# Graph attention, first layer: adjacency read by source quarters and transposed on VectorE, zeros masked through ScalarE and GpSimd, one head without outer product

**Trace summary.** How to read it: one execution, slowest core, us unless ns; L and a number is a source line. 1 busy time by engine, 2 the same in 40 slices (tenths; PEclk the granted TensorE clock), 3 DMA queues, 4 the chain that set the end, 5 groups by cost and what they waited for, 6 DMA issues and landing times. The chain is left out here.

```text
span 5743.0 us, 87810 instructions
## 1 busy us (share of the span) xinstructions
PE 5456.3 (95%) x29264; PEld 2735.3 (48%) x29264; DVE 4651.5 (81%) x3988; ACT 3451.9 (60%) x5003; POOL 2413.2 (42%) x2448
## 2 busy tenths in 40 slices
PE   5899999999999999999999999985999999999998
PEld 4233223232232322322323223324888888888887
DVE  5889889898898898988989889764777777777775
ACT  2667667676676766766767667752444444444443
POOL 1656566565565665655656556550000000000000
PEclk8899999999999999999999999997999999999999
DMA  5544444444444444444444444229988888888883
GB/s 194 190 151 165 149 151 164 151 153 159 151 163 149 147 169 138 173 140 152 163 151 149 164 155 163 89 52 159 184 159 162 164 159 162 165 161 159 162 165 72
DMA packets 476492, 879.51 MB, mean 153 GB/s; under 512 B 24768, under 2 KB 336704, under 8 KB 475968
## 3 DMA queue, kind: packets, MB, share of 16 engines
q1 hardware_dynamic: 475968, 873.07, 57.5%
HBM read 856.03 MB, written 16.91 MB: 152 GB/s over the span
## 5 line engine op out<-in xcount | busy, mean ns | idle before, releaser
L924 ACT ACTIVATE l_W<-l_ab,fac_t 128x512 f32<-128x512 f32 x3072 | 1995.0, 712 | 1079.8 <-PE l_den L1013 1023.9
L761 DVE SCALAR_TENSOR_TENSOR l_W<-l_W,l_gT 128x2048 f32<-128x2048 f32 x1024 | 2325.9, 2278 | 66.9 <-POOL l_W L851 41.4
L1011 PE MATMUL l_acc<-l_W,V 128*64 128x512 f32 x8192 | 2009.1, 612 | 69.4 <-DVE l_W L761 69.2
L1272 PE MATMUL l_acc<-l_x,l_w 128*128 128x257 f32 x8192 | 1782.0, 380 | 66.1 <-DMA l_x<-x_dram 57.3
L1272 PEld LDWEIGHTS l_acc<-l_x,l_w 128*128 128x128 f32 x8192 | 1556.7, 190 | 291.3 <-issue 59.5
L1238 ACT ACTIVATE l_w<-l_at,neg_bound,sq 128x512 f32<-128x512 f32 x1024 | 777.2, 806 | 1009.2 <-PE l_acc L1272 978.4
L851 POOL TENSOR_SCALAR l_W<-l_ab,fac_t 128x512 f32<-128x512 f32 x1024 | 775.1, 757 | 1397.6 <-PE l_den L1013 1269.5
L857 POOL TENSOR_TENSOR adj_ring<-adj_ring,l_hide 128x1024 f32<-128x1024 f32 x512 | 1236.7, 2415 | 5.4 <-DVE l_hide L769 5.4
L1013 PE MATMUL l_den<-l_W,fac_z 128*32 128x512 f32 x8192 | 1094.4, 606 | 0.0
L1176 DVE SCALAR_TENSOR_TENSOR l_w<-l_at,l_w 128x1024 f32<-128x1024 f32 x512 | 623.6, 1218 | 481.6 <-ACT l_w L1238 481.6
L1011 PEld LDWEIGHTS l_acc<-l_W,V 128*64 128x64 f32 x8192 | 500.8, 137 | 842.2 <-issue 751.9
(11 more groups left out here) (93 smaller groups left out, 988.0 us busy)
## 6 DMA issues: line engine op xcount, KB each, us to landing
adj_ring<-in_adj_dram SPq DMA_DIRECT2D x128, 2048.0 KB, 7.8
adj_ring<-in_adj_dram SPq DMA_DIRECT2D x512, 512.0 KB, 9.0
l_mx_in<-in_adj_dram SPq DMA_DIRECT2D x480, 512.0 KB, 3.7
f_first<-in_adj_dram SPq DMA_DIRECT2D x32, 512.0 KB, 4.6
l_ab<-a_dram SPq DMA_DIRECT2D x64, 256.0 KB, 5.2
f_x_in<-in_x_dram SPq DMA_DIRECT2D x16, 512.0 KB, 5.2
E<-in_x_dram SPq DMA_DIRECT2D x64, 128.0 KB, 3.2
x_dram<-l_y SPq DMA_DIRECT2D x64, 128.0 KB, 3.6
```

The source lines that it names most:

```text
L761: dve.scalar_tensor_tensor(out=w, in0=w, scalar=1.0, in1=gT[c % RING][:, :].unsqueeze(1).to_broadcast([P, H, SUP]), op0=ALU.max, op1=ALU.m ...
L924: last = act.activation(W[:, c % RING, h, :], ab[:, h, :], ACT.Copy, scale=F.t[:, c, h:h + 1])
L1011: pe.matmul(acc[h // 2][half, :], V[:, c, h, :], W[:, c % RING, h, :], start=(c == 0), stop=(c == T - 1))
L1272: mm = pe.matmul(acc[b][it][:, 0:D + 1], w[:, g % RING, h * SUP + it * P:h * SUP + (it + 1) * P], X1[:, c, :], start=(c == 0), stop=(c == ...
```

**Timings so far.**

| | before |
|---|---|
| median of 3 runs | 5745.78 us (5744.81 to 5748.1) |
| the profiled execution's own time, and its span | 5744.64 us, 5743.0 us |
| TensorE matmul busy | 5456.3 us, 95% |
| VectorE busy | 4651.5 us, 81% |
| ScalarE busy | 3451.9 us, 60% |
| GpSimd busy | 2413.2 us, 42% |
| first layer's matmuls, first to last | 168.4 to 3858.4 us |
| VectorE, row maximum in layer 0 (480 operations) | 580.8 us |
| VectorE, finding zeros in layer 0 (512 operations) | 369.6 us |

**Computes.**

```
# layer 0: four heads of 64
Wh = x @ W                                   # [n, 4, 64]
e  = leaky_relu(e_i[:, None] + e_j[None, :], 0.2) + adj    # masked where adj == 0
x  = layernorm(x + elu(softmax(e, axis=1) @ Wh))
# layer 1
logits = adj * (x @ H_v)[None, :]            # masked where adj == 0
x  = layernorm(x + softmax(logits, axis=1) @ x)
```

**Change tried.** The first layer now reads adj in the second layer's windows, once. Of each pair of chunks ScalarE makes |adj| x 1e37 into a side buffer and exp(adj - m) in place, with its row sums; GpSimd clamps the side buffer to at most 0.0625 and multiplies it into the exponential, so that zeros of adj become 0. VectorE transposes the pair into PSUM by 32 x 32 blocks. TensorE's transposes are gone. One maximum for all rows takes the place of the row maxima; it starts from the first 512 rows' and is raised once a block from the sums, by way of a round through DRAM and a logarithm. ScalarE makes two outer products, GpSimd one; for the fourth head VectorE takes max(a, 1/t) with 1/t as a scalar, with another scaling of the values, times exp(adj). The tables of x, the values and the factors are laid out by source quarters, and the guard has more terms.

```diff
+HUGE = 1.0e37
+SHOWN = 0.0625
+HA = 2
+HD = 3
+U_LIMIT = 1.0e10
...
+            def load(s, k):
+                gate(sp, turned, s * PAIRS + WP * (k - RING + 1), sp_passed)
+                load_window(sp, R, adj, (s + k // NW) * SUP, k % NW, R.loaded0)
...
+            def spread_top(s):
+                gate(sp, top_made, s + 1, sp_passed)
+                sp.dma_start(sh.top_dram.rearrange("o p -> p o"), top[:, :]).then_inc(top_stored, 16)
+                gate(sp, top_stored, s * 16 + 16, sp_passed)
+                sp.dma_start(tops[:, :], sh.top_dram.to_broadcast([P, P])).then_inc(tops_loaded, 16)
...
+                    if h == HD:
+                        gate(sp, a_taken, s, sp_passed)
+                    elif h >= HA:
                         gate(sp, at_pool, s * T, sp_passed)
...
+            def turn(s, g):
+                need(dve, g_made, s * PAIRS + (g + 1))
+                need(dve, w_made, s * T + 2 * (g - 1))
+                dve.transpose(gT[g % 2][:, :, :].rearrange("p h (b i) -> p b h i", b=WB),
+                              win[:, g // WP % RING, :, g % WP * 64:(g % WP + 1) * 64].rearrange("p b (h i) -> p b h i", h=2)
+                              ).then_inc(turned, 1)
+
             def weigh(s, c):
+                if c == 0:
+                    dve.drain()
+                    need(dve, ab_loaded[HD], s * 16 + 16)
+                    dve.tensor_copy(ab[:, HD, :], a_next[:, :]).then_inc(a_taken, 1)
+                    dve.drain()
                 need(dve, at_act, s * T + (c + 1))
                 need(dve, at_pool, s * T + (c + 1))
-                need(dve, gt_made, s * T + (c + 1))
-                w = W[:, c % RING, :, :]
-                dve.scalar_tensor_tensor(out=w, in0=w, scalar=1.0,
-                                         in1=gT[c % RING][:, :].unsqueeze(1).to_broadcast([P, H, SUP]),
+                need(dve, turned, s * PAIRS + (c // 2 + 1))
...
+                g = gT[c // 2 % 2][:, c % 2, :]
+                w = W[:, c % RING, 0:HD, :]
+                dve.scalar_tensor_tensor(out=w, in0=w, scalar=1.0, in1=g.unsqueeze(1).to_broadcast([P, HD, SUP]),
+                                         op0=ALU.max, op1=ALU.mult)
+                dve.scalar_tensor_tensor(out=W[:, c % RING, HD, :], in0=ab[:, HD, :], scalar=F.t[:, c, HD:H], in1=g,
                                          op0=ALU.max, op1=ALU.mult).then_inc(w_made, 1)
...
-            def hide_zeros(s, g, it):
-                n = s * (NGR * IT) + (g * IT + it)
-                need(dve, adj_loaded[g % RING], s * 32 + 16 * (g // RING + 1))
-                need(dve, hidden, n - 1)
-                dve.tensor_scalar(hide[:, it % 2, :], G[:, g % RING, it, :], 0.0, HIDDEN,
-                                  ALU.is_equal, ALU.mult).then_inc(hide_made, 1)
-
-            def row_max(s, m):
-                need(dve, mx_loaded[m % 2], (s - 1) * (NMX * 8) + 16 * (m // 2 + 1))
-                dve.reduce_max(mx_part[:, m:m + 1], mx_in[:, m % 2, :], AX.X).then_inc(mx_read, 1)
-
-            def finish_max(s, parts):
-                dve.drain()
-                dve.tensor_reduce(mx4[:, :], parts, AX.X, ALU.max)
-                dve.drain()
-                need(dve, nm_taken, s)
-                dve.tensor_scalar(nm_next[:, :], mx4[:, :], 0.0, -1.0, ALU.max, ALU.mult).then_inc(nm_made, 1)
-                dve.drain()
-                dve.tensor_tensor(out=sh.low[:, :], in0=sh.low[:, :], in1=nm_next[:, :], op=ALU.min)
+            def take_top(s):
+                need(dve, exp_made, s * PAIRS + TOP_AT + AHEAD + 1)
+                dve.reduce_max(top[:, :], F.sums[:, :], AX.X).then_inc(top_made, 1)
+
+            def grow(s):
+                need(dve, tops_loaded, s * 16 + 16)
+                dve.reduce_max(grown[:, :], tops[:, :], AX.X)
+                dve.drain()
+                dve.tensor_scalar(grown[:, :], grown[:, :], 1.0, None, ALU.max).then_inc(grown_made, 1)
...
             def body(s, first, last):
                 for c in range(T):
+                    g = c // 2 + 1
+                    if c == 2 * TOP_AT:
+                        take_top(s)
+                    if c % 2 == 0 and g < PAIRS:
+                        turn(s, g)
+                    elif c % 2 == 0 and not last:
+                        turn(s + 1, 0)
...
-                pool.tensor_scalar(W[:, c % RING, H - 1, :], ab[:, H - 1, :], F.t[:, c, H - 1:H], 0.0,
-                                   ALU.mult, ALU.add).then_inc(at_pool, 1)
-
-            def hide_add(s, g, it):
-                n = s * (NGR * IT) + (g * IT + it)
-                need(pool, hide_made, n + 1)
-                pool.tensor_tensor(out=G[:, g % RING, it, :], in0=G[:, g % RING, it, :], in1=hide[:, it % 2, :],
-                                   op=ALU.add).then_inc(hidden, 1)
+                for h in range(HA, HD):
+                    last = pool.tensor_scalar(W[:, c % RING, h, :], ab[:, h, :], F.t[:, c, h:h + 1], 0.0, ALU.mult, ALU.add)
+                last.then_inc(at_pool, 1)
+
+            def mask(s, g):
+                gate(pool, exp_made, s * PAIRS + (g + 1), pool_passed)
+                part = win[:, g // WP % RING, :, g % WP * 64:(g % WP + 1) * 64]
+                pool.tensor_scalar(shown[:, g % 2, :, :], shown[:, g % 2, :, :], SHOWN, 0.0, ALU.min, ALU.max)
+                pool.drain()
+                pool.tensor_tensor(out=part, in0=part, in1=shown[:, g % 2, :, :], op=ALU.mult).then_inc(g_made, 1)
...
+                    g = c // 2 + AHEAD - 1
+                    if c % 2 == 0 and g < PAIRS:
+                        mask(s, g)
+                    elif c % 2 == 0 and not last:
+                        mask(s + 1, g - PAIRS)
...
-                for h in range(H - 1):
+                for h in range(HA):
                     if c == 0:
                         need(act, ab_loaded[h], s * 16 + 16)
                     last = act.activation(W[:, c % RING, h, :], ab[:, h, :], ACT.Copy, scale=F.t[:, c, h:h + 1])
-                    if c == T - 1 and h < H - 2:
+                    if c == T - 1 and h < HA - 1:
                         last.then_inc(ab_used, 1)
                 last.then_inc(at_act, 1)
 
-            def exponentiate(s, g, it):
-                n = s * (NGR * IT) + (g * IT + it)
-                need(act, hidden, n + 1)
-                act.activation(G[:, g % RING, it, :], G[:, g % RING, it, :], ACT.Exp, bias=nm[:, it:it + 1], scale=1.0
-                               ).then_inc(g_made, 1)
-
-            def take_max(s):
-                need(act, g_made, s * (NGR * IT))
-                need(act, nm_made, s + 1)
-                act.activation(nm[:, :], nm_next[:, :], ACT.Copy).then_inc(nm_taken, 1)
+            def exponentiate(s, g):
+                if g % WP == 0:
+                    k = g // WP
+                    need(act, window_loaded[k % RING], s * (NW // RING * 16 * Q) + 16 * Q * (k // RING + 1))
+                need(act, g_made, s * PAIRS + (g - 1))
+                if g == TOP_AT + AHEAD + 1:
+                    need(act, top_made, s + 1)
+                part = win[:, g // WP % RING, :, g % WP * 64:(g % WP + 1) * 64]
+                act.activation(shown[:, g % 2, :, :], part, ACT.Abs, scale=HUGE)
+                act.activation(part, part, ACT.Exp, bias=nm[:, 0:1], scale=1.0, accum_out=F.sums[:, g:g + 1]).then_inc(exp_made, 1)
+
+            def raise_max(s):
+                need(act, grown_made, s + 1)
+                act.activation(log_grown[:, :], grown[:, :], ACT.Ln)
+                act.drain()
+                act.activation(nm[:, :], log_grown[:, :], ACT.Identity, bias=nm[:, 0:1], scale=-1.0)
...
-            def turn(s, c):
-                if c % CG == 0:
-                    need(pe, g_made, s * (NGR * IT) + (c // CG + 1) * IT)
-                need(pe, w_made, s * T + (c - RING + 1))
-                for it in range(IT):
-                    last = pe.transpose(gT[c % RING][:, it * P:(it + 1) * P],
-                                        G[:, c // CG % RING, it, (c % CG) * P:(c % CG + 1) * P], sh.ident[:, :])
-                last.then_inc(gt_made, 1)
...
-                    turn_ahead(s, c + 3, last)
```

More of the change, by code:

```diff
@@ L148, in _ @@
                     sp.wait_ge(x_used, u * 2 + (k + 1))
-                    sp.dma_start(X[:, k, :, :],
-                                 x[bass.ds((u * U + k * XB) * P, XB * P), :].rearrange("(t p) d -> p t d", p=P)
-                                 ).then_inc(x_loaded[k], 16)
+                    for q in range(parts):
+                        rows = P // parts
+                        sp.dma_start(X[q * rows:(q + 1) * rows, k, :, :],
+                                     x[bass.ds((u * U + k * XB) * rows + q * QW, XB * rows), :].rearrange("(t p) d -> p t d", p=rows)
+                                     ).then_inc(x_loaded[k], 16)
                     if adj is not None:
@@ L506 @@
 IT = SUP // P
-CG = 8
-NGR = T // CG
 RING = 4
-MXQ = 1024
-NMX = IT * (N // MXQ)
 Q = 4
```

(152 more changed lines are left out.)

65 lines of the change are left out of this document (32 added, 33 removed).

**Effect.** Run time went down by 3.2%.

The changed kernel takes 5562.01 us (median of 4 runs, 5558.87 to 5565.14) against 5745.3 us: a ratio of 0.968, 95% interval 0.9664 to 0.9697. It is faster by 183 us. The forecast gain was 395 us, and 5,562 lies above the range of 5,230 to 5,530.

A forecast was written before the change was run, and what follows sets the result against it. VectorE was to bound the first layer, just above TensorE, at 3.2 us a chunk with waiting; second layer unchanged. 5,746 - 440 (gain) + 45 (filling, maximum, guard) = 5,351 us; predicted 5,350 us, range 5,230 to 5,530.

The forecast's parts named there:

- TensorE's transposes leave the limiting engine: First layer, TensorE: four transposes a chunk go, 44.2 us plus 3.3 us idle of a 240 us window, leaving 2.92 us a chunk.
- VectorE becomes the limit at 3.0 to 3.1 us a chunk: First layer: VectorE's weighing, fourth head's operation, half a transpose and closing work sum to 3.0 to 3.1 us, just above TensorE.
- GpSimd and ScalarE stay below: First layer, per chunk: GpSimd needs nearly 3.0 us with its closing work, ScalarE 2.5 us or a little more.
- 0.15 us a chunk for waiting: First layer: four close engines and factor rows reloaded at 16 target blocks add about 0.15 us, giving 3.2 us a chunk.
- 440 were forecast: First layer: gain of 0.43 us a chunk over 1,024 chunks, 440 us.
- the 45 us set against the gain: Costs of pipeline filling, the wait for a new maximum and the longer guard: some 45 us.
- What it counted as closing work: First layer, VectorE: about 0.1 us a chunk within its 3.0 to 3.1 us.
- The rival that the prediction named: First layer: GpSimd cannot run beside VectorE's new operations; 3.87 us a chunk, about 6,020 us; chance of slower by over 0.2%: 0.05.

**Why the prediction was wrong.**

The prediction had the direction and the new limit right. It failed in its allowance for waiting: one wait of VectorE for GpSimd, which it did not count, cost the changed kernel 197 of the 212 us by which it missed the forecast (5,562 against 5,350). Point by point:

**TensorE's transposes leave the limiting engine: right.** They were put at 47.5 us of a 240 us window, which left 2.92 us of TensorE's time a chunk. In undisturbed stretches after the change TensorE takes 2.87 us a chunk. It is no longer the first limit.

**VectorE becomes the limit at 3.0 to 3.1 us a chunk: right.** It was busy for 3187 us of the first layer's 3501, 3.11 us a chunk. The fourth head's own operation was a little dearer (0.729 us in place of 0.6), the transposes cost 1.259 us a pair (1.234 in the second layer). With the wait described below taken away, VectorE was busy for 96% of the first layer, and leaving out the fourth head's operation as well made the kernel 119 us faster (5365.0 to 5246.0 us), and the first layer alone 159 us shorter. The margin is small: VectorE then had 0.66 us a chunk less to do, but TensorE was busy for 96%, and the chunk fell only from 3.23 to 3.08 us.

**GpSimd and ScalarE stay below: right.** GpSimd was busy for 2681 us, 2.62 us a chunk (forecast nearly 3.0; the clamp took 1.04 us in place of 1.45), ScalarE for 2497 us, 2.44 us a chunk (forecast 2.5).

**0.15 us a chunk for waiting: this step failed.** The prediction added about 0.15 us a chunk to VectorE's work, because four engines were close and the factor rows are reloaded at each block. VectorE was idle for 314 us of the first layer, 0.31 us a chunk. Of that, 180.5 us, 0.18 a chunk, was one wait, and it is the main cause of the missing gain. In the closing work of each block (its residual and layer norm, done in small steps among the next block's chunks) VectorE's row statistics need a residual from GpSimd that stands two chunks later in GpSimd's program, behind a clamp and a multiplication of the change (1.04 and 2.38 us). The multiplication took the place of an addition of 2.42 us; the clamp is new. Each of 60 statistics waited 3.0 us. With the statistics moved three chunks later in VectorE's order, and nothing computed differently, the kernel took 5365.0 us against 5562.0; with the residual moved three chunks earlier in GpSimd's order instead, 5368.2 us. In both the wait was gone. Less work on VectorE did not take it away: with the fourth head's operation left out and the order of the change kept, the kernel took 5442.6 us and VectorE waited 326 us there.

**The rest of the sum came out right partly by luck.** With either order mended the kernel is within 20 us of the 5,350 forecast, and the first layer takes 3.23 us a chunk, where 3.2 was forecast. But in the kernel with the later statistics the first layer gained 379 us (3,691 to 3,312) where 440 were forecast, and the 45 us set against the gain, for pipeline filling, the new maximum and the guard, did not show ahead of the first layer or behind it; what they cost within it was not measured. The two differences, 61 and 45 us, largely cancel.

**Why the profile before gave little warning.** The same wait was there, 95 us of the first layer in 46 places, ahead of the same operation. VectorE was 88% busy and TensorE 97%, so it probably cost nothing; no run reordered the kernel before to show that. The prediction summed the work of each engine and asked which sum was largest; it did not ask which waits the new limiting engine already had. What it counted as closing work was 0.1 us a chunk of busy time, and the wait within it was not counted. Carried over unchanged it would have been 0.09 us a chunk; it became 0.18. Whether the new clamp or the new pace doubled it was not separated.

**Where the change's gain went, then.** Of the 380 us that the same work gives in a better order (5745.45 to 5365.03 us), 197 were lost through that order, more than half. The rival that the prediction named, GpSimd held off by VectorE's new operations, did not happen: the multiplication on GpSimd took 2.38 us beside them, the addition before 2.42.

**What stays open.** About 0.13 us a chunk of VectorE's idle time, 129 us, remains with the statistics three chunks later. Of it 51 us stand before the weighing and 48 us before the transposes; their causes were not divided further. The 197 us between the medians are not all traced: in the two profiled executions the first layer fell by 189 us, VectorE's idle time by 185 and its busy time by 4.

**What to carry to other kernels.**

When a change moves the limit from one engine to another, list the waits of the engine that becomes the limit in the profile before, however harmless they were there: idle time that cost nothing can become part of the path, as 95 us of it did here and grew to 180. Look above all at small steps that cross engines, and compare their places in the two programs: a consumer that stands ahead of its producer in program order works only as long as the producer's engine runs far enough ahead. Here GpSimd went from 60% to 77% busy in the first layer while VectorE became the limit, and the two effects were not told apart. The repair added no work here: move the consumer some chunks later (5365.0 us), or the producer earlier (5368.2 us).

**What the runs showed of the hardware.**

**The waits cost TensorE some of its clock as well.** In the changed kernel TensorE stood still for 3.27 us at 2084.2 us, after the statistics' wait, and for 6.98 us at 2127.9 us, at a block boundary. The windows around them (the clock is the third number from the right, as a share of full speed):

```profile
2078.00:2084.00 6.00, 5.82 (x36) 1.28 (x32) 3.18 (x3) 4.23 (x7) 5.10 (x5) 1.00 0.00 0
2084.00:2087.00 3.00, 0.16 (x4) 0.00 (x0) 2.64 (x4) 1.76 (x4) 2.55 (x4) 1.00 0.00 0
2087.00:2090.00 3.00, 2.56 (x8) 0.58 (x8) 2.90 (x3) 0.00 (x0) 2.37 (x1) 0.72 0.01 4
2090.00:2093.00 3.00, 3.00 (x16) 0.69 (x16) 3.00 (x4) 0.91 (x2) 0.70 (x1) 0.71 1.06 221
2093.00:2100.00 7.00, 7.00 (x45) 1.44 (x40) 6.79 (x7) 5.93 (x10) 4.52 (x5) 1.00 1.12 194
...
2134.90:2139.00 4.10, 4.09 (x10) 0.98 (x13) 4.00 (x5) 0.00 (x0) 0.52 (x1) 0.50 0.58 105
```

The first matmuls behind the long gap, and a group at full clock:

```profile
2134.91 3.68 PE L1014 MATMUL l_acc<-l_W,V 128*64 128x512 f32 x8 [6.98 <-issue]
...
2141.17 1.94 PE L1014 MATMUL l_acc<-l_W,V 128*64 128x512 f32 x8
```

Behind the short gap the granted clock is 0.72 and 0.71 on the mean of a window, between the levels of 2.4 and 1.2 GHz; behind the long one it is 0.50, the lower level. The first group of matmuls took 2.84 and 3.68 us there, against 1.94 at full clock. With the statistics three chunks later, and the wait gone, TensorE's granted clock in the first layer rose from 0.96 to 0.98, and its busy time fell from 3089 to 3030 us for the same matmuls. Since VectorE was the limit, this was probably not the main cost; no run separated it.

**The score on VectorE, which reads two operands from SBUF, was held until GpSimd was done.** The score (row times vector, 128x256) took from 0.405 to 2.531 us in the changed kernel. One of its slow cases in the timeline, and a fast one that begins just before GpSimd does:

```profile
2029.06 2.39 POOL L867 TENSOR_TENSOR adj_ring<-adj_ring,l_shown 128x1024 f32<-128x1024 f32 x1
...
2029.64 2.09 DVE L815 CUSTOM_DVE_ANT_0 l_ex<-l_y,hv 128x256 f32<-128x256 f32 x1
...
2068.36 0.41 DVE L815 CUSTOM_DVE_ANT_0 l_ex<-l_y,hv 128x256 f32<-128x256 f32 x1
...
2068.55 1.11 POOL L865 TENSOR_SCALAR l_shown<-l_shown 128x1024 f32<-128x1024 f32 x1
```

The slow one ends at 2031.73, 0.28 us behind GpSimd's multiplication. In the changed kernel each of the 44 scores (of 64) that took more than 0.45 us ended 0.26 to 0.29 us behind an operation of GpSimd. If the fastest time is its own, all 60 in the first layer's window, 84.1 us, cost an estimated 60 us more than their work (84.1 - 60 x 0.41). The Trainium skill states under "SBUF — State Buffer", section "Who interferes with whom", that a VectorE instruction with two SBUF inputs contends with a GpSimd instruction that reads SBUF, and that one with a single SBUF input outside the two-port modes does not. This trace agrees with both: the weighing, with one operand in SBUF and the other in PSUM, took 1.731 to 1.756 us in all of its 1,024 instances, beside GpSimd's multiplications too. The copy of the fourth head's factor row at each block's start reads a single operand from SBUF and was held all the same. It took from 0.427 to 2.477 us, and its slow cases ended the same 0.28 us behind GpSimd; the trace does not show in which mode it ran.

**A logarithm among exponentials cost two table loads a block.** ScalarE loaded a table of 1.283 us ahead of each block's logarithm and another ahead of the exponential that followed, 31 loads and 39.7 us in the first layer:

```profile
L952 ACT ACT_TABLE_LOAD x16 | 20.5, 1283 | 0.3
L948 ACT ACT_TABLE_LOAD x15 | 19.2, 1283 | 0.1
```

The Trainium skill, "ScalarE: Activation LUTs", section "Table sets: the hidden batching unit", counts one load for a logarithm followed by an exponential, since one set holds both. This trace shows two a block, and here the measurement decides; which sets were loaded, it does not show. The absolute value between two exponentials loaded nothing.
